# Four score banks and one sums bank in the attention stage of a transformer block

## The diff under test

The bank PD joins the score banks, which makes four; index `kc % 3` becomes `kc % 4`. Both parities of the passes now use the same sums bank, the second half of PA, and the first PV product of a pass waits for the later one of the last two broadcast copies.

```diff
-              dict(ap=PC[:, :], exp=0)]
-    sums_banks = [PD[:, :], PA[:, 512:1024]]
+              dict(ap=PC[:, :], exp=0), dict(ap=PD[:, :], exp=0)]
+    sums_banks = [PA[:, 512:1024], PA[:, 512:1024]]
...
         def emit_pv(kc, pb, j0, cw):
-            wpv = (("sA", stbank[kc % 3]["exp"]),)
+            wpv = (("sA", stbank[kc % 4]["exp"]),)
             if kc == 0:
-                wpv = wpv + (("sV", pvb["free"]), ("sA", bc_last[g % 2]))
+                wpv = wpv + (("sV", pvb["free"]), ("sA", max(bc_last)))
...
-            bk = stbank[kc % 3]
+            bk = stbank[kc % 4]
...
-                bk = stbank[kci % 3]
+                bk = stbank[kci % 4]
```

## The computation

```
x = x + layernorm(attn(layernorm(x), w_in, w_out))
x = x + layernorm(ffn(layernorm(x), ...))

# attn: 32 query heads, 8 key/value heads, head size 128, S = 2048
scores = einsum('bqhgd,bkhd->bhgqk', rope(q), rope(k)) / sqrt(128)
scores = where(causal, scores, -1e30)
out    = einsum('bhgqk,bkhd->bqhgd', softmax(scores), v) @ w_out.T
# ffn: out = (x * (routing @ in_scale)) @ sign(w).T * (routing @ out_scale) + bias
```

## The kernel as it stood

| | before |
|---|---|
| median of 3 runs | 10168.99 us (10125.32 to 10213.47) |
| profiled execution: its time | 10086.33 us |
| profiled execution: span of its slowest core | 10084.8 us |
| spans of the 8 cores | 10053.4 to 10084.8 us |
| mean granted clock of the cores | 0.667 to 0.672 |
| PE busy | 6374.9 us (63%) |
| ScalarE (ACT) busy | 1988.2 us (20%) |
| VectorE (DVE) busy | 1394.8 us (14%) |

### Profiler output for the unedited kernel

The page is one execution under the profiler, slowest core; times in us unless marked ns, Lnnn a source line. Parts: engine busy times, 40 slices in busy tenths (PEclk is TensorE's granted clock), DMA queues, the critical chain, the costliest instruction groups (busy, mean ns, idle before and its releaser), DMA issues.

```text
span 10084.8 us, 67713 instructions; the slowest of 8 cores (10053.4 to 10084.8 us)
## 1 busy us (share of the span) xinstructions
PE 6374.9 (63%) x22496; PEld 2169.6 (22%) x22496; DVE 1394.8 (14%) x1412; ACT 1988.2 (20%) x3313; POOL 248.3 (2%) x283
## 2 busy tenths in 40 slices
PE   1377777794667777777777777688860128888500
PEld 1133333341111111111111111233330013333200
DVE  3211111101000000000000000000014451000144
ACT  2100000003433332222222222000002221111111
POOL 0011111100000000000000000000000000000000
PEclk5688888895555555555555555699985558999755
DMA  2211111121000000000000000322212231221233
GB/s 85 74 39 38 38 38 38 38 57 72 10 24 6 6 22 4 4 4 4 3 3 3 3 3 3 96 49 50 50 59 109 107 104 31 48 48 36 73 146 133
DMA packets 118325, 443.03 MB, mean 44 GB/s; under 512 B 13665, under 2 KB 87521, under 8 KB 88033
## 3 DMA queue, kind: packets, MB, share of 16 engines
q0 software_dynamic: 16912, 119.74, 6.6%
q10 hardware_dynamic: 12962, 176.18, 4.5%
q1 hardware_dynamic: 88128, 142.78, 3.9%
HBM read 415.78 MB, written 142.61 MB: 55 GB/s over the span
## 4 chain that ended last, share of the span: by engine, by line
PE 61%; DMA 12%; ACT 11%; DVE 7%; issue 7%; another core or an unknown queue 1%; ACTq 1%; POOL 1%; DVEq 0%; POOLq 0%; SPq 0%
PE PB L358 5%; PE PA L358 5%; PE PB L562 4%; PE PB L572 4%; DMA wq_sb<-wqkv 4%; PE PF L537 3%; PE PE L537 3%; PE PB L859 3%; PE PA L859 3%; ACT ptb L594 3%; PE PB L697 3%; PE PA L697 3%; PE PD L544 3%; PE PA L544 3%; DVE stats L228 3%
## 5 line engine op out<-in xcount | busy, mean ns | idle before, releaser
L594 ACT ACTIVATE ptb<-PB 128x512 bf16<-128x512 f32 (+3 forms) x896 | 451.1, 533 | 1309.2 <-PE PC L572 729.5
L358 PE MATMUL PB<-arena,wq_sb 128*128 128x512 bf16 x2048 | 473.8, 394 | 122.8 <-DMA wq_sb<-wqkv 122.8
L537 PE MATMUL PE<-ptb,vtm 128*128 128x512 bf16 (+3 forms) x640 | 341.9, 534 | 330.0 <-ACT ptb L594 330.0
L537 PE MATMUL PF<-ptb,vtm 128*128 128x512 bf16 (+3 forms) x640 | 341.9, 534 | 328.8 <-ACT ptb L594 328.8
L358 PE MATMUL PA<-arena,wq_sb 128*128 128x512 bf16 x2048 | 473.7, 394 | 104.8 <-DMA wq_sb<-wqkv 104.8
L562 PE MATMUL PB<-q_sb,k_sb 128*128 128x512 bf16 (+3 forms) x896 | 485.2, 542 | 6.1
L572 PE MATMUL PB<-nmxT_sb,ones_bf 1*128 1x512 bf16 (+3 forms) x896 | 485.0, 541 | 0.0
L859 PE MATMUL PB<-wslot,arena 128*128 128x512 bf16 x1344 | 302.0, 383 | 71.5 <-ACT wslot L829 71.5
L697 PE MATMUL PB<-wslot,arena 128*128 128x512 bf16 x1344 | 300.1, 385 | 59.1 <-DMA wslot<-wout 59.1
L544 PE MATMUL PA<-ptb,ones_bf 128*1 128x512 bf16 (+3 forms) x640 | 332.6, 520 | 0.0
L544 PE MATMUL PD<-ptb,ones_bf 128*1 128x512 bf16 (+3 forms) x640 | 332.6, 520 | 0.0
(11 more groups left out here) (193 smaller groups left out, 6422.1 us busy)
## 6 DMA issues: line engine op xcount, KB each, us to landing
x_t<-xin ACTq DMA_DIRECT2D x32, 2048.0 KB, 9.2
wq_sb<-wqkv POOLq DMA_DIRECT2D x48, 1024.0 KB, 8.9
wslot<-wout POOLq DMA_DIRECT2D x32, 1024.0 KB, 17.1
x2s<-ln2tmp SPq DMA_DIRECT2D x16, 2048.0 KB, 6.3
wslot<-wffn POOLq DMA_DIRECT2D x32, 1024.0 KB, 16.6
x_t<-x2s ACTq DMA_DIRECT2D x16, 2048.0 KB
out<-y_t SPq DMA_DIRECT2D x16, 2048.0 KB, 9.8
Qs<-qout_sb SPq DMA_DIRECT2D x128, 128.0 KB, 7.0
```

The lines of the kernel that those rows point to most:

```text
L358: do("tensor", lambda e, p=p, ec=ec, tb=tb, a=sl["ap"]: e.matmul(a[:, :], wq_sb[p][:, ec * 128:(ec + 1) * 128], arena[:, ec * S + tb * 512 ...
L537: a=pvb["ap"]: e.matmul(a[:, j0 * 128: j0 * 128 + cw], vtm[:, kc * 1024 + H * 128: kc * 1024 + (H + 1) * 128], ptb[pb][:, j0 * 128: j0 * 1 ...
L594: e.activation(ptb[pb][:, j0 * 128: j0 * 128 + cw], a[:, j0 * 128: j0 * 128 + cw], AF.Exp, bias=0.0, scale=1.0),
```

## Expected

PE was taken as the bound in attention, with a hole in every step. Removing 659 us of waits before the products with V from 10169 us gave 9510 us, with the clock left at 0.50; range 9400 to 9600 us.

## Timing with the edit

Run time went down by 7.4%.

| | before | after |
|---|---|---|
| median of 10 runs | 10247.26 us (10083.89 to 10306.97) | 9412.58 us (9387.56 to 9655.55) |
| ratio after / before | | 0.9264, 95% interval 0.922 to 0.9308 |
| attention, from its first query-norm matmul to its last store | 3953.6 us | 3265.2 us |
| span of core 0 | 10084.8 us | 9367.4 us |

The kernel became 7.4% faster. In some executions of either kernel the cores of a die ran at a lower granted clock and took longer (in the profiled execution after, cores 4 to 7, with 0.670 against 0.682 and up to 9544.1 us), so the ratio is taken without those executions, and the readings of after are those of core 0, on the other die.

What follows compares the result with a forecast made beforehand.

Steps and rivals of the forecast that it cites:

- The main cause: Attention, products with V: each waits for the newest pair's exponential, not its own; PE idles 1.38 us of a 5.69 us step.
- The sum: Attention, before the two PV groups: 658.8 us of idle time drops out, 512 waits of 1.29 us; 10169 - 659 = 9510 us.
- The starting point: Whole kernel before the change: 10169 us, from which the forecast subtracted 659 us.
- No new wait: Attention step: no other wait comes ahead; 4.31 us of PE work against about 1.1 us of ScalarE.
- The shared sums bank is free: Head's end: sharing costs nothing, as the next head's exponentials stand behind the broadcast copy in ScalarE's queue.
- The slower outcome: Head's end: waiting for the copy before costs over 5.2 us on each of 128 heads; 10200 us or more.
- The clock stays at 0.50: Attention: PE's granted clock remains 0.50, 1.2 GHz, after the holes go.
- or one column: Attention: the mix, half of the matmuls using one row or one column, was taken to keep the clock at 0.50.
- The rival: Attention: steady work raises the clock to 2.4 GHz for much of the heads, about 8700 us; chance 12%.

## Afterwards

### Why the prediction was right, and in which step it missed

**The main cause.** The product with V did not wait for its own exponential. Its wait was read from the score bank's record (the count of ScalarE's last exponential on that bank) when the instruction was emitted, and with three banks and pairs in flight that record had been overwritten by the newest chunk of the pair behind. Each of 512 times PE stood for about 1.3 us until ScalarE had finished a pair that PE did not need yet. With four banks the record is still the own one. With the change the idle time before these products fell from 658.8 us to 0.0, and attention from 3953.6 to 3265.2 us. That it was the recorded count and not the room is shown from both sides: with three banks and only the count put right attention took 3271.1 us, and with four banks and the old count 3947.7 us.

**The sum** was forecast as 659 us, the idle time that the profile gave. Attention gave 688.4. The 29 us more are in the same holes: a step became 1.43 us shorter, where 1.38 us had been called idle, since the modelled end of a matmul lies past the next one's earliest start. The term was 4% too small; a hole is measured from start to start.

**The starting point** was mis-sized by more. The forecast subtracted from 10169 us, the median of the three runs then known. The execution whose profile gave the 659 us took 10086.33 us, and the shortest of ten runs 10083.89; 10086.33 - 688.4 = 9397.9 us is within 15 us of the 9412.58 us measured. The forecast of 9510 was 97 us high: both errors, the start 83 us too high and the gain 29 us too small, point the same way. The measured median stands 13 us above the lower end of the range of 9400 to 9600, and four of the ten runs took less than 9400 us, so that the number fell inside owes something to luck; the mechanism does not.

**No new wait** in place of the old: right. The scores wait 1.5 us in all, and the exponentials, 1.1 us in a step of 4.26 us, run beside PE.

**The shared sums bank is free:** right, for the reason given, that ScalarE copies the bank out before it comes to the next head. With nothing but the sharing done to the kernel before, attention took 3953.8 us against 3953.6, and the copy was over before PE's first matmul of the next head. The slower outcome, 10200 us or more by a wait for that copy in each head, did not come.

**The clock stays at 0.50:** right. The reason was half right. The forecast took the mix of narrow matmuls as the cause: half of them use one row of the array (the one that adds the bound of the row maximum to the scores) or one column (the softmax sums). With only the one-row matmul widened to 128 rows, the added ones zero, the granted clock of attention was 0.79 over the stage, as high as with both widened (0.79); the one-column matmul, a quarter of all, did not hold it down. The step that missed is this "or one column". The rival, that steady work alone would raise the clock and bring 8700 us, did not happen: after the change PE was busy for 363.03 us of 400 and stayed at 1.2 GHz, while the kernel before with its holes, and with both narrow matmuls widened, went up to 0.84 with PE busy for 296.55 us of 500. Whether it is the one row as such or the gap of 0.1 us between starts that goes with it was not fully parted, since widening takes both away; the like gaps beside the one-column matmul did not hold the clock, nor did the longer holes.

The Trainium skill, "TensorE: Matmul & The Clock Gate", section "What's actually happening", says that the clock is set by how busy PE has been of late. If busy is taken as the profile's busy time, this case's rows do not agree for this mix: attention with the one-row matmul and PE busy for 363.03 us of 400 had 0.50, attention with holes and full rows, busy for 1728.62 us of 2870, had 0.75. Here the measurement decides.

### What to carry to other kernels

A wait taken from a shared record is right only while the record still belongs to the item. Where buffers rotate modulo n and the consumer is emitted later, keep the count with the item; too new a count is safe and silent, and shows only as idle time on the consumer that ends with the producer's newest work (1.38 us here, about 1.1 of them the two newest exponentials) and not with its own. When such holes have gone and PE is dense, look at the granted clock next: here the one-row matmul beside it was worth more (3265.2 us to 2237.4 us of attention by widening it with zeros) than the whole change.

### What the runs showed of the hardware

- With one matmul in four at one row, the granted clock stayed at 0.50 for the whole stage, with PE dense for the length of a head. With this matmul widened to 128 rows, with the same number of moving columns and the same result, it rose to 1.00 inside a head (0.50, 0.68 and 1.00 in the first three stretches of 2 us of the head read), and the kernel took 8613.34 us, or 8116.99 us with the one-column matmul widened too. That the rows are the cause, and not the gap that goes with them, is not shown.
- A matmul of 512 columns next to one of another width (one row or one column) starts about 0.1 us later: 0.53 us from start to start against 0.42 at 1.2 GHz, 0.31 against 0.22 at 2.4 GHz. Among full-width matmuls the weight load (0.10 us) runs beside the matmul ahead; next to a narrow one it begins with its own matmul.
- The Trainium skill, "TensorE: Matmul & The Clock Gate", section "The mechanism", states that a weight load overlaps matmuls in flight only when their row group differs, and a few lines ahead that one which goes to the background weight buffer is pulled ahead too. The rows here do not agree with the first: full-height loads were hidden behind full-height matmuls, which share all their rows, at 0.22 us from start to start. Where such a load goes, no trace here shows.
- With full-width matmuls the holes cost more than the idle time that the profile names: attention took 2921.0 us with them and 1983.9 us without, 937 us for 659 us of idle time. A part is the modelled end again: the hole read takes 1.54 us from start to start for 1.38 us of idle time, which over 512 holes is some 80 us (an estimate). The score matmuls waited longer (32.8 us against 4.8 before those of one bank), and the granted clock was lower too (0.75 against 0.79); how the remaining 170 us or so divide was not read.
